# Routed experts: where the weight splits, the scatters and the row loads stand in each engine's order

## The chip, the cores and the metric

One Trainium2 core runs one program. The metric is the device time of one execution in microseconds (us), the median of the runs shown. A difference is read beside the spread of those runs, 1527.41 to 1528.28 us.

## The reference

A block of three residual stages on `x` of 2048 tokens x 128 features, all in float32:

```
x = x + 0.5 * ffn(layernorm(x))
x = x + attention(layernorm(x))          # 16 heads of 64, causal, low-rank k and v
x = x + 0.5 * ffn(layernorm(x))          # the same weights as the first

ffn(x):
    shared = mean over 2 experts of  gelu(x @ sW1 + sb1) @ sW2 + sb2
    gates  = x @ rW + rb                          # 8 experts
    top 2 of 8 gates per token, softmax over the two -> share
    moe    = sum over the two chosen experts of share * (gelu(x @ W1[e] + b1[e]) @ W2[e] + b2[e])
    return shared + moe                           # 128 -> 512 -> 128
```

The change touches the two ffn stages alone.

## The kernel before, in words

**Units.** An ffn works in units of 512 tokens with one expert. Units 0 to 7 (`SHARED` = 8) are the two shared experts on four groups of 512 tokens. Units 8 to 22 (`ROUTED` = 15, `NU` = 23 in all) are routed: tokens are sorted by expert, and each routed unit is 512 rows of the sorted list, all of one expert. Every product is made in three passes of a high and a low float32r part (hi x hi, hi x lo, lo x hi). So one unit is, on TensorE, a first layer of 4 x 3 matmuls of 512 columns (lines 1255 to 1257) and a second layer of 4 x 3 (lines 1327 to 1329). ScalarE takes each of the four hidden blocks through Gelu twice (lines 757 and 758, float32 and rounded), and VectorE subtracts the two for the low part (line 926).

**The route.** VectorE works out each token's two experts (`choices`), TensorE counts tokens by expert (`route`, lines 1335 to 1342), VectorE makes of it each token's place in the sorted list (`first_places`, `place_u` for the first choice, and `other_places` for the second choice and each unit's expert). GpSimd then writes all 4096 rows (2 choices of 2048 tokens) with 32 indirect DMAs of 128 rows to `x_sorted` in DRAM (`scatter_x`, line 635).

**One routed unit.** The sync engine's queue (SP) loads the expert's split weights (1 MB, from `w_split`) into one of four slots, its biases, and the 512 sorted rows (258 KB) into one of three buffers `xs` (`load_unit`, lines 389 to 410). TensorE turns the rows into columns (`turn_rows`, line 1352, into bank 4), ScalarE rounds them (`round_rows`, line 746), VectorE subtracts for the low part (`split_rows_of`, line 967, which also takes the row numbers `row_u`), then the first layer may start. After the second layer VectorE adds the bias (`take_output`, line 978), TensorE turns the result back (`turn_output`, line 1362, into bank 5), VectorE copies it to a ring `y_tok` of two buffers (`copy_tokens`, line 951), and GpSimd scatters it with 4 indirect DMAs of 128 rows to `y_parts` in DRAM (`scatter_y`, line 644). When all units are scattered, SP loads `y_parts` back (`load_back`) and VectorE adds it, weighted by the shares, to the residual (line 902).

**The weight splits,** in the first ffn only: for each of the 8 routed experts ScalarE rounds W1 (`round_w1`, line 736), VectorE rounds W2 and subtracts for W1's low part (`split_weights`, lines 1081 and 1083), and GpSimd subtracts for W2's low part (`lo_w2`, line 625). They go after units 0, 1, 2, 3, 5, 7, 8 and 9 (`SPLIT_AT`). SP saves each split to `w_split` in DRAM (`save_split`), from which both ffns load. Experts 4 to 7 are split into two buffers that are free only once an earlier split is saved (`split_before`).

**The order of the work** is written out by hand on each engine; waits are semaphores, and each engine goes through its own list in order. In the kernel before:

- TensorE, unit u: first layer of u; the route after unit 1's first layer (`ROUTE_AT` = 1); turn the rows of unit u + 1; return the sum of the shared experts of a group of tokens (`return_shared`, after units 4, 6, 8 and 10); second layer of u - 1; turn the output of u - 2. The second layers of units 6 and 7 therefore stand behind the turning of the first two routed units' rows.
- ScalarE: the eight Gelus of u, a weight round, the rounding of the rows of u + 1. VectorE: the four subtractions of u, the places after u = 0 and u = 1, a weight split, the subtraction of the rows of u + 1, the output of u - 1, the copy of u - 2.
- GpSimd, first ffn: W2's low parts of the shared experts and of experts 0 and 1, then `scatter_x` with the low parts of experts 2 to 5 between its 32 DMAs (`LOW_AFTER`), then experts 6 and 7, then `scatter_y` of the 15 units.
- SP: `load_units` waits for all places and for the whole of `scatter_x`, then goes unit by unit: weights, biases, rows; from the third unit on, in the first ffn, it saves one of the late splits behind each unit's loads. The weights of a unit wait until the unit four before it (its slot) is done (`y_added`); the rows until the rows three before are turned and split.

The lines of `load_unit` that order the loads:

```
if f == 0: sp.wait_ge(w_saved[S + min(i, E - 1)], 16)
if before is not None: sp.wait_ge(y_added, f * NU + before + 1 + CR_YA)
e = sp.value_load(expert_u[0:1, i:i + 1], ...)
```

## Time and profile before

| | |
|---|---|
| median of 3 runs | 1527.64 us (1527.41 to 1528.28) |
| the profiled execution | 1525.76 us, of which the span from first to last instruction is 1523.8 us |
| busy in the span | TensorE 1312.7 us (86%), VectorE 1134.9 (74%), ScalarE 1019.9 (67%), GpSimd 427.4 (28%) |
| first ffn | from the start to about 258 us |
| attention | about 258 to 1311 us |
| second ffn | about 1311 us to the end |
| mean granted TensorE clock | 0.936 |

The page's row of the granted clock in 40 slices of the span (tenths of full speed, 9 is 90% or more), under the busy tenths of TensorE and GpSimd:

```
PE    7825982889999999999999999999999998858981
POOL  4641555530220212203203113022120300271553
PEclk 8957997779999999999999999999999999789996
```

A slice is 38 us. The busy shares say which engine works; in a kernel with stages one looks at each stage by itself, for what its waits end on.

### The profile page before, as it was taken

What the parts mean: (1) busy time and instruction counts of PE and PEld (TensorE: products, weight loads), DVE (VectorE), ACT (ScalarE), POOL (GpSimd) and SP (SyncE); (2) the same over time, 40 slices, a digit from 0 to 9 for tenths busy, and PEclk for the clock granted to TensorE, in tenths of its full rate; (3) what the DMA queues carried; (4) which work ended last, traced back from release to release, by engine and by line L of the source; (5) the groups of instructions that cost most, each with busy time, mean ns of one, the idle gap of its engine ahead of it and who ended that gap; (6) DMA issues with size and microseconds to landing.
All of it is one profiled execution on the core that took longest, in us unless ns stands there. A gap on an engine that the chain in (4) does not pass through costs nothing. (4 is left out here: it accounts for less than half of the span.)

```text
span 1523.8 us, 20591 instructions
## 1 busy us (share of the span) xinstructions
PE 1312.7 (86%) x6142; PEld 919.6 (60%) x6142; DVE 1134.9 (74%) x2447; ACT 1019.9 (67%) x2052; POOL 427.4 (28%) x423
## 2 busy tenths in 40 slices
PE   7825982889999999999999999999999998858981
PEld 5624772456666666665665666666666565646771
DVE  6914664778889789798798888978969877645663
ACT  4714761367787777867868778787786786555770
POOL 4641555530220212203203113022120300271553
PEclk8957997779999999999999999999999999789996
DMA  8535652110101101101011010110110101125543
GB/s 301 197 116 190 227 174 65 28 31 17 39 14 41 36 14 41 31 17 46 9 39 43 9 39 18 37 40 11 42 35 12 41 12 67 40 71 189 194 158 92
DMA packets 81518, 107.45 MB, mean 71 GB/s; under 512 B 24217, under 2 KB 65875, under 8 KB 73970
## 3 DMA queue, kind: packets, MB, share of 16 engines
q1 hardware_dynamic: 75520, 97.69, 21.8%
q0 software_dynamic: 5888, 8.46, 1.7%
q8 instruction: 49, 0.80, 0.2%
q14 instruction: 61, 0.50, 0.1%
HBM read 62.63 MB, written 27.74 MB: 59 GB/s over the span
## 5 line engine op out<-in xcount | busy, mean ns | idle before, releaser
L1181 DVE TENSOR_TENSOR w_hi<-hbuf,w_hi 128x512 fp32r<-128x512 f32 (+3 forms) x640 | 418.7, 655 | 99.1 <-ACT w_hi L825 57.2
L823 ACT ACTIVATE hbuf<-bank 128x512 f32<-128x512 f32 (+3 forms) x640 | 343.4, 537 | 209.9 <-PE bank L1483 100.0
L825 ACT ACTIVATE w_hi<-bank 128x512 fp32r<-128x512 f32 (+3 forms) x640 | 340.9, 533 | 0.0
L1118 DVE TENSOR_REDUCE max_part<-bank 128x1 f32<-128x512 f32 x384 | 260.9, 683 | 23.8 <-PE bank L1435 20.7
L644 POOL DMA_INDIRECT y_parts<-xn,row_u x120 | 117.1, 976 | 137.0 <-DVE xn L951 108.9
L1115 DVE CUSTOM_DVE_ANT_0 bank<-bank,mask_qk 128x128 f32<-128x128 f32 (+3 forms) x256 | 125.2, 492 | 32.6 <-PE bank L1435 32.1
L685 POOL TENSOR_TENSOR k_cross_B<-qk_stage,k_rows_B 64x512 fp32r<-64x512 f32 x32 | 42.1, 1316 | 376.8 <-ACT k_rows_B L774 376.7
L1505 PE MATMUL bank<-w_hi,w_lo 128*65 128x512 f32 (+1 forms) x320 | 127.5, 398 | 17.2 <-DVE w_hi L1181 16.1
L1435 PE MATMUL bank<-w_lo,w_hi 65*128 65x512 f32 (+2 forms) x320 | 139.3, 451 | 1.5 <-DVE max_part L1118 1.0
L1482 PE MATMUL bank<-w_hi,w_lo 67*128 67x512 f32 (+1 forms) x320 | 125.3, 392 | 10.2 <-ACT w_hi L825 6.4
L757 ACT ACTIVATE hbuf<-bank,bias_cols 128x512 f32<-128x512 f32 x120 | 84.1, 701 | 74.7 <-issue 66.0
L1482 PE MATMUL bank<-q_rows_B,k_rows_B 128*128 128x512 f32 (+1 forms) x320 | 127.1, 397 | 2.5 <-DMA q_rows_B<-max_lo 1.1
L1505 PE MATMUL bank<-w_hi,v_B 128*65 128x512 f32 (+1 forms) x320 | 121.8, 381 | 7.0 <-DVE w_hi L1181 6.8
L685 POOL TENSOR_TENSOR xnT_lo<-qk_stage,w_lo 64x512 fp32r<-64x512 f32 x32 | 41.1, 1284 | 304.6 <-ACT qk_stage L782 304.3
L1435 PE MATMUL bank<-k_rows_B,q_rows_B 128*128 128x512 f32 (+2 forms) x320 | 121.5, 380 | 1.0
L1483 PE MATMUL bank<-xnT_hi,xnT_lo 128*128 128x512 f32 (+1 forms) x320 | 118.5, 370 | 0.0
L1483 PE MATMUL bank<-q_cross_B,k_cross_B 128*128 128x512 f32 (+1 forms) x320 | 116.8, 365 | 0.0
L1506 PE MATMUL bank<-w_hi,w_lo 128*65 128x512 f32 (+1 forms) x320 | 115.8, 362 | 0.0
L1507 PE MATMUL bank<-w_hi,w_lo 128*65 128x512 f32 (+1 forms) x320 | 115.8, 362 | 0.0
L1507 PE MATMUL bank<-w_hi,v_B 128*65 128x512 f32 (+1 forms) x320 | 114.9, 359 | 0.0
L1506 PE MATMUL bank<-w_hi,v_B 128*65 128x512 f32 (+1 forms) x320 | 114.8, 359 | 0.0
L926 DVE TENSOR_TENSOR q_rows_B<-hbuf,q_cross_B 128x512 fp32r<-128x512 f32 x96 | 67.6, 711 | 51.3 <-ACT q_cross_B L758 51.3
(216 smaller groups left out, 2781.5 us busy)
## 6 DMA issues: line engine op xcount, KB each, us to landing
w_hi<-w_split SPq DMA_DIRECT2D x17, 1024.0 KB
w_lo<-w_split SPq DMA_DIRECT2D x15, 1024.0 KB, 4.8
xnT<-x_sorted SPq DMA_DIRECT2D x30, 258.0 KB, 5.1
w_split<-split SPq DMA_DIRECT2D x6, 1024.0 KB, 7.8
qk_stage<-in_L_ffn_W SPq DMA_DIRECT2D x16, 256.0 KB, 5.8
qk_stage<-y_parts SPq DMA_DIRECT2D x16, 256.0 KB, 4.8
xnT_lo<-w_lo SPq DMA_DIRECT2D x8, 512.0 KB, 4.9
xnT_hi<-w_hi SPq DMA_DIRECT2D x8, 512.0 KB, 6.5
```

The costliest lines, as they stand in the source:

```text
L644: pool.indirect_dma_start(y_parts, bass.IndirectOffsetOnAxis(row_u[:, i, a:a + 1], 0), y_tok[i % 2][:, a, :], None, bounds_check=TOP * T - ...
L823: act.activation(prob[:, n % 2, 0:width], bank[n % 2][:, 0:width], ACT.Exp, scale=SCALE)
L825: act.activation(prob_hi[:, n % 4, 0:width], bank[n % 2][:, 0:width], ACT.Exp, scale=SCALE)\
L1115: dve.tensor_tensor_reduce(src, src, mask_qk[:, BANK - width:BANK], 1.0, -BIG, ALU.add, ALU.max, max_part[:, i, part:part + 1]).then_inc(m ...
L1118: dve.reduce_max(max_part[:, i, part:part + 1], src, axis=AX.X).then_inc(mx_read, 1)
L1181: dve.tensor_tensor(prob_lo[:, n % 2, 0:width], prob[:, n % 2, 0:width], prob_hi[:, n % 4, 0:width].bitcast(F32), ALU.subtract).then_inc(p ...
L1435: pe.matmul(dst[:, 0:width], q_rows[h][rows, i * P:(i + 1) * P], k_rows[h][rows, part * BANK:part * BANK + width], start=True, stop=True). ...
L1482: pe.matmul(dst[:, 0:width], k_rows[h][rows, keys], q_rows[h][rows, queries], start=True, stop=False)
L1483: ins = pe.matmul(dst[:, 0:width], k_cross[h][:, keys], q_cross[h][:, queries], start=False, stop=not diagonal)
L1505: pe.matmul(dst, hi, prob_hi[:, n % 4, cols], start=j == 0, stop=False)
L1506: pe.matmul(dst, lo, prob_hi[:, n % 4, cols], start=False, stop=False)
L1507: pe.matmul(dst, hi, prob_lo[:, n % 2, cols], start=False, stop=j == GQ * g + GQ - 1).then_inc(pv_mm, 1)
```

## The change

- Unit order on TensorE: the route follows the first layer of unit 0. The second layer of a shared unit follows the next unit's first layer, and that of unit 7 and all of `return_shared` are done before any rows are turned. The rows of a routed unit are turned two units ahead (the first two before unit 8), and the output of u - 2 is turned ahead of the rows of u + 2, both between first and second layer.
- VectorE makes the first choice's places before unit 0's subtractions and the rest after them; it makes W2's low parts of the routed experts too. ScalarE and VectorE split weights after units 1, 2, 3, 4, 6, 7, 8 and 9. GpSimd keeps the shared experts' parts and otherwise only scatters.
- SP: the weights of the first two routed units, and two late saves, go ahead of the wait for `scatter_x`; then three units' rows, and from there each unit's rows are loaded ahead of the weights of the unit before it. The wait for the weights moves from VectorE's row subtraction to TensorE's first layer.
- `y_tok` has four buffers.

```diff
-    ROUTE_AT = 1
...
-    RETURN_AT = {4: [0], 6: [1], 8: [2], 10: [3]}
+    RETURN_AT = {4: [0], 5: [1], 7: [2]}
+    Y_RING = 4
     EARLY = 4
-    SPLIT_AT = [0, 1, 2, 3, 5, 7, 8, 9]
-
-    LOW_AFTER = {6: S + 2, 10: S + 3, 18: S + 4, 28: S + 5}
...
-        y_tok = [xn[:, i * GQ:(i + 1) * GQ, :] for i in range(2)]
+        y_tok = [xn[:, i * GQ:(i + 1) * GQ, :] for i in range(Y_RING)]
...
-            def load_unit(f, i):
+            def load_weights(f, i):
...
+            def load_rows(f, i):
                 if f * ROUTED + i >= XS:
...
             def load_units(f):
                 sp.wait_ge(placed, 3 * f + 3)
-                sp.wait_ge(x_scattered, 16 * TOP * TILES * (f + 1))
                 if f == 0:
                     sp.wait_ge(b_saved, 16)
-                for i in range(ROUTED):
-                    load_unit(f, i)
-                    e = S + EARLY + i - 2
-                    if f == 0 and i >= 2 and e < ALL:
+                for i in range(2):
+                    load_weights(f, i)
+                if f == 0:
+                    for e in range(S + 4, S + 6):
                         save_split(e)
+                sp.wait_ge(x_scattered, 16 * TOP * TILES * (f + 1))
+                for i in range(XS):
+                    load_rows(f, i)
+
+                for i in range(2, ROUTED):
+                    if i > XS and i + 1 < ROUTED:
+                        load_rows(f, i + 1)
+                    load_weights(f, i)
+                    if i == XS:
+                        load_rows(f, i)
+                        load_rows(f, i + 1)
+                    if f == 0 and 3 <= i < 5:
+                        save_split(S + 3 + i)
 
             def load_back(f):
-                for i in range(ROUTED - 2, ROUTED):
-                    sp.wait_ge(y_scattered[i % 2], scatters_of(f, i))
+                for i in range(ROUTED - Y_RING, ROUTED):
...
-                        if f == 0 and k * TILES + a + 1 in LOW_AFTER:
-                            lo_w2(LOW_AFTER[k * TILES + a + 1])
...
-            for e in range(S, S + 2):
-                lo_w2(e)
             scatter_x(0)
             second_choice(0)
-            for e in range(S + E - 2, ALL):
-                lo_w2(e)
             for i in range(ROUTED):
                 scatter_y(0, i)
...
+                    if u == SHARED - 1:
+                        round_rows(0)
+                        round_rows(1)
+                    if SHARED <= u < NU - 2:
+                        round_rows(u + 2 - SHARED)
 
...
                 choices(f)
-                for u in range(NU + 2):
+                first_places(f)
+                for u in range(NU):
                     n = f * NU + u
-                    if u < NU:
-                        for ht in range(HT):
-                            dve.tensor_tensor(h_lo[u % 2][:, ht, :], hbuf[:, u % 2 * HT + ht, :],
-                                              h_hi[u % 2][:, ht, :].bitcast(F32), ALU.subtract).then_inc(h_split, 1)
+                    for ht in range(HT):
+                        if ht == HT // 2 and u - 2 >= SHARED:
+                            copy_tokens(f, u - 2 - SHARED)
+                        dve.tensor_tensor(h_lo[u % 2][:, ht, :], hbuf[:, u % 2 * HT + ht, :],
+                                          h_hi[u % 2][:, ht, :].bitcast(F32), ALU.subtract).then_inc(h_split, 1)
                     if u == 0:
-                        first_places(f)
-                    if u == 1:
                         other_places(f)
                     if u == SHARE_AT:
                         shares(f)
+                    if 1 <= u != SHARED:
+                        take_output(f, u - 1)
+                    for g in RETURN_AT.get(u, []):
+                        add_back(f, g)
                     if f == 0:
                         for e in split_after(u):
                             split_weights(e)
-                    if SHARED <= u + 1 < NU:
-                        split_rows_of(f, u + 1 - SHARED)
-                    if 1 <= u < NU + 1:
-                        take_output(f, u - 1)
-                    for g in RETURN_AT.get(u, []):
-                        add_back(f, g)
-                    if u - 2 >= SHARED:
-                        copy_tokens(f, u - 2 - SHARED)
+                    if u == SHARED - 1:
+                        take_output(f, u)
+                        add_back(f, GROUPS - 1)
+                        split_rows_of(f, 0)
+                        split_rows_of(f, 1)
+                    if SHARED <= u < NU - 2:
+                        split_rows_of(f, u + 2 - SHARED)
+                copy_tokens(f, ROUTED - 2)
+                take_output(f, NU - 1)
+                copy_tokens(f, ROUTED - 1)
...
-                if i >= 2:
-                    dve.wait_ge(y_scattered[i % 2], scatters_of(f, i - 2))
-                dve.tensor_copy(y_tok[i % 2].rearrange("p a c -> p (a c)"), bank[5][:]).then_inc(y_tok_copied, 1)
+                if i >= Y_RING:
+                    dve.wait_ge(y_scattered[i % Y_RING], scatters_of(f, i - Y_RING))
+                dve.tensor_copy(y_tok[i % Y_RING].rearrange("p a c -> p (a c)"), bank[5][:]).then_inc(y_tok_copied, 1)
...
-                dve.wait_ge(slot_loaded[slot_of(SHARED + i)], loads_of(f, SHARED + i))
...
-                hi, lo, w2_hi, _ = parts(split_at(e))
+                hi, lo, w2_hi, w2_lo = parts(split_at(e))
                 dve.tensor_copy(w2_hi, w2_raw(e)).then_inc(w2_hi_routed, 1)
                 dve.wait_ge(w1_hi_ready, e + 1)
                 dve.tensor_tensor(lo, w1_raw(e), hi.bitcast(F32), ALU.subtract).then_inc(w1_lo_routed, 1)
+                dve.wait_ge(w2_hi_routed, e - S + 1)
+                dve.tensor_tensor(w2_lo, w2_raw(e), w2_hi.bitcast(F32), ALU.subtract).then_inc(w2_lo_routed, 1)
...
+                        pe.wait_ge(slot_loaded[slot_of(u)], loads_of(f, u))
...
-                for u in range(NU + 2):
-                    if u < NU:
-                        first_layer(u)
-                    if u == ROUTE_AT:
+                for u in range(SHARED):
+                    first_layer(u)
+                    if u == 0:
                         route()
-                    if SHARED <= u + 1 < NU:
-                        turn_rows(u + 1 - SHARED)
+                    else:
+                        second_layer(u - 1)
                     for g in RETURN_AT.get(u, []):
                         return_shared(g)
-                    if 1 <= u < NU + 1:
+                second_layer(SHARED - 1)
+                return_shared(GROUPS - 1)
+                turn_rows(0)
+                turn_rows(1)
+                for u in range(SHARED, NU):
+                    first_layer(u)
+                    if u - 2 >= SHARED:
+                        turn_output(u - 2 - SHARED)
+                    if u + 2 < NU:
+                        turn_rows(u + 2 - SHARED)
+                    if u > SHARED:
                         second_layer(u - 1)
-                    if SHARED <= u - 2 < NU:
-                        turn_output(u - 2 - SHARED)
+                turn_output(ROUTED - 2)
+                second_layer(NU - 1)
+                turn_output(ROUTED - 1)
```

(ScalarE's and VectorE's calls of `round_rows` and `split_rows_of` move alike.)

## Rows read from the trace of the kernel before

**Rows 1.** Windows by stage: TensorE, weight load, VectorE, ScalarE, GpSimd, PEclk, DMA, GB/s.
```profile
24.50:73.80 49.30, 45.27 (x194) 35.08 (x194) 43.68 (x88) 38.73 (x66) 25.49 (x21) 0.92 0.70 229
73.80:108.70 34.90, 5.09 (x17) 4.21 (x17) 5.44 (x8) 3.90 (x7) 20.43 (x18) 0.56 0.32 106
108.70:148.50 39.80, 23.44 (x96) 18.22 (x95) 19.22 (x29) 17.18 (x29) 2.53 (x2) 0.79 0.53 178
148.50:238.90 90.40, 82.73 (x397) 65.92 (x396) 57.52 (x99) 62.15 (x107) 47.66 (x49) 1.00 0.55 182
...
1355.50:1378.40 22.90, 5.27 (x17) 4.26 (x17) 3.06 (x6) 3.47 (x6) 10.29 (x9) 0.63 0.40 138
1378.40:1492.30 113.90, 102.61 (x491) 81.50 (x490) 72.66 (x124) 77.82 (x134) 47.96 (x49) 1.00 0.51 169
```

**Rows 2.** SP's waits, 24 to 110 us: us in total, times, longest.
```profile
SPq L396 <- DMA x_sorted<-x_rows,place_u: 31.3, 1, 31.3
```

**Rows 3.** TensorE's timeline after the first gap: start, length, [idle before <-releaser].
```profile
103.61 1.11 PE L1352 MATMUL bank<-ident,xnT 128*128 128x128 f32 x4 [29.81 <-DMA xnT<-x_sorted]
...
104.95 0.63 PE L1328 MATMUL bank<-q_rows_B,w_hi 128*128 128x512 f32 x1
```

**Rows 4.** VectorE's timeline, 120 to 121 us.
```profile
120.58 0.43 DVE L1081 CAST split<-qk_stage 128x512 fp32r<-128x512 f32 x1 [5.45 <-DMA w_split<-split]
```

**Rows 5.** TensorE's timeline of one routed unit, 155 to 163 us.
```profile
155.75 0.50 PE L1255 MATMUL bank<-xnT_hi,w_hi 128*128 128x512 f32 x1 [0.56 <-DVE xnT_lo L967]
...
158.62 0.60 PE L1352 MATMUL bank<-ident,xnT 128*128 128x128 f32 x4
158.97 0.48 PE L1327 MATMUL bank<-k_cross_B,w_lo 128*128 128x512 f32 x1
...
161.84 0.60 PE L1362 MATMUL bank<-ident,raw 128*128 128x128 f32 x4
163.01 0.50 PE L1255 MATMUL bank<-xnT_hi,w_lo 128*128 128x512 f32 x1 [0.58 <-DVE xnT_lo L967]
```

**Rows 6.** TensorE's timeline around the route, 29 to 34 us.
```profile
29.44 0.39 PE L1255 MATMUL bank<-xnT_hi,w_lo 128*128 128x512 f32 x1
...
33.15 0.23 PE L1338 MATMUL bank<-chosen_b,earlier_b 128*128 128x136 bf16 x1
```

**Rows 7.** VectorE's timeline from the choices to the first split, 28 to 37 us.
```profile
28.76 0.17 DVE L1010 TENSOR_TENSOR stat<-stat 128x16 f32<-128x16 f32 x1
...
33.96 0.19 DVE L1038 TENSOR_TENSOR gate<-bank,limits 128x32 f32<-128x32 f32 x1 [0.94 <-PE bank L1340]
...
36.10 0.18 DVE L1031 CAST place_u<-place_f 128x16 uint32<-128x16 f32 x1
36.19 0.42 DVE L1081 CAST split<-qk_stage 128x512 fp32r<-128x512 f32 x1
36.52 0.68 DVE L1083 TENSOR_TENSOR split<-qk_stage,split 128x512 fp32r<-128x512 f32 x1
```

**Rows 8.** Line 635, first ffn: ns min/median/max, first and last start, idle.
```profile
L635 POOL DMA_INDIRECT x_sorted<-x_rows,place_u x32: 954/959/1475, 46.8 to 94.4; - x32
...
  issue: 9.1, 32
```

**Rows 9.** The same scatters of line 635 in the second ffn.
```profile
L635 POOL DMA_INDIRECT x_sorted<-x_rows,place_u x32: 954/958/1466, 1323.0 to 1364.0; - x32
```

**Rows 10.** SP's timeline: the first load of sorted rows.
```profile
98.71 0.43 SPq L409 DMA_DIRECT2D xnT<-x_sorted  x1
```

**Rows 11.** VectorE's timeline: the first rows' subtraction.
```profile
105.48 0.68 DVE L967 TENSOR_TENSOR xnT_lo<-bank,xnT_hi 128x512 fp32r<-128x512 f32 x1
```

**Rows 12.** VectorE's timeline at the end: the copy of the third last unit.
```profile
1489.79 0.67 DVE L951 COPY xn<-bank 128x512 f32<-128x512 f32 x1
```

**Rows 13.** GpSimd's timeline at the end: first scatter of the third last unit.
```profile
1491.24 0.98 POOL L644 DMA_INDIRECT y_parts<-xn,row_u  x1 [1.77 <-DVE xn L951]
```

**Rows 14.** SP's timeline at the end: the load of the scattered outputs.
```profile
1507.52 4.75 SPq L429 DMA_DIRECT2D qk_stage<-y_parts  x8
```

More of the change, by code:

```diff
@@ L302, in macaron_kernel @@
         y_tok_mm, y_tok_copied = sem("y_tok_mm"), sem("y_tok_copied")
-        y_scattered = [sem(f"y_scattered_{i}") for i in range(2)]
+        y_scattered = [sem(f"y_scattered_{i}") for i in range(Y_RING)]
         y_back_loaded = [sem(f"y_back_loaded_{g}") for g in range(GROUPS)]
@@ L333, in split_after, with wait_split @@
             return [S + e for e in range(E) if SPLIT_AT[e] == u]
-        def wait_w1_lo(engine, e):
+        def wait_split(engine, e):
             if e < S:
                 engine.wait_ge(w1_lo_ready, e + 1)
+                engine.wait_ge(w2_lo_ready, e + 1)
             else:
                 engine.wait_ge(w1_lo_routed, e - S + 1)
+                engine.wait_ge(w2_lo_routed, e - S + 1)
         def scatters_of(f, i):
-            return 16 * GQ * (f * sum(j % 2 == i % 2 for j in range(ROUTED)) + i // 2 + 1)
+            return 16 * GQ * (f * sum(j % Y_RING == i % Y_RING for j in range(ROUTED)) + i // Y_RING + 1)
         def loads_of(f, u):
@@ L619, in lo_w2 @@
             def lo_w2(e):
-                if e < S:
-                    pool.wait_ge(w2_hi_ready, e + 1)
-                else:
-                    pool.wait_ge(w2_hi_routed, e - S + 1)
+                pool.wait_ge(w2_hi_ready, e + 1)
                 _, _, hi, lo = parts(split_at(e))
@@ L956, in split_rows_of @@
                 dve.wait_ge(xs_rounded, m + 1)
-                dve.wait_ge(slot_loaded[slot_of(SHARED + i)], loads_of(f, SHARED + i))
                 if i == 0:
                     dve.wait_ge(placed, 3 * f + 3)
-                if f and i < 2:
-                    dve.wait_ge(y_scattered[i], scatters_of(0, ROUTED - 1 - (ROUTED - 1 - i) % 2))
+                if f and i < Y_RING:
+                    dve.wait_ge(y_scattered[i], scatters_of(0, ROUTED - 1 - (ROUTED - 1 - i) % Y_RING))
                 dve.wait_ge(xs_loaded[i % XS], 16 * (sum(j % XS == i % XS for j in range(ROUTED)) * f + i // XS + 1))
```

45 lines of the change are left out of this document (21 added, 24 removed).

## The prediction, made before the changed kernel was run

> **What bounds the kernel now.** I read the row of 40 slices first: TensorE is busy 9 tenths and more through attention, and weakest at two places, one in each ffn. The windows view, cut at those places, gives the stages [rows 1] (its columns: length, then busy us of TensorE, TensorE's weight loads, VectorE, ScalarE and GpSimd, then clock, DMA share and rate). In the first ffn there are four: the shared experts (24.5 to 73.8 us, TensorE 45.3 busy of 49.3); a gap (34.9 us, TensorE busy 5.1, GpSimd 20.4); a stretch of stalls (39.8 us, 23.4 busy, clock 0.79); and a steady part (90.4 us, 82.7 busy, clock 1.00). The second ffn has the gap (22.9 us, 5.3 busy) and a routed part of 113.9 us with 102.6 busy. In the gap TensorE's timeline shows who is late: 29.81 us idle, released by the load of the sorted rows [rows 3], and the queue's waits say that SP stood 31.3 us on the scatter that writes them [rows 2]. So the chain is route, places, 32 scatters, load, turn, round, subtract, first layer. In the stretch of stalls VectorE stands 5.45 us on the save of an earlier split before it can round the next one [rows 4]. In the steady part a unit takes 163.01 - 155.75 = 7.26 us, and TensorE waits 0.56 to 0.58 us at its end for the subtraction of the rows just turned [rows 5]. At the end of each ffn GpSimd still has three units' scatters to write before the load back.
>
> The sums are made on the profiled execution: span 1523.8 us, 1525.76 us in all, so 1.96 around it; the median of the runs is 1.9 above that execution.
>
> **Rows of the first ffn, ready earlier.** The route takes the place of unit 1's first layer: 29.44 instead of 33.15, 3.7 us earlier [rows 6]. The choices, whose last operation is at 28.76 [rows 7], don't hold it. VectorE's first place operation followed the route by 33.96 - 33.15 = 0.81, and from it to the end of `place_u` (36.10 + 0.18) passed 2.32 [rows 6, 7]. So the places are there at 29.44 + 0.81 + 2.32 = 32.6, and GpSimd, with no split ahead, starts at 32.8 instead of 46.8 [rows 8]. In the second ffn, where nothing stands between the scatters, first to last start took 41.0 us [rows 9], 1.32 each: 0.96 for one and 9.1/32 = 0.28 before it [rows 8]. In the first ffn it was 47.6 with four splits between. VectorE has more to do beside it now, so I take 43.5: last start 76.3. From last start to the issue of the first rows' load it was 98.71 - 94.4 = 4.3 [rows 8, 10], with unit weights, biases and a late wait in it, which now stand ahead; bounds 1.3 (one scatter) and 4.3, I take 2.4: 78.7. The load lands 103.61 - 98.71 = 4.9 later (83.6), and from there to the end of the subtraction it is 105.48 + 0.68 - 103.61 = 2.55 [rows 3, 10, 11]: 86.2, plus 0.75 because the second unit's rows are turned and rounded between. First routed unit at 87.0 instead of 108.7: **21.7 us**.
>
> Is anything else late by then? TensorE has the rest of the shared stage: 45.3 us were busy to 73.8, the second layers of units 6 and 7 and the returns (5.1 us busy in the gap) follow: done near 80. VectorE had 43.7 busy of the 49.3, and gets six further subtractions for W2 in that stretch, 6 x 0.68 = 4.1 [rows 1, 7]; it ends near 79 to 81, before the rows land at 83.6, but with 3 us to spare only. SP now has two late saves ahead of its wait for the scatter; they need splits that VectorE makes after units 6 and 7, near 77. Where this is later than 78.7 the rows slip one to one; bound 0 to +8.
>
> **Routed stage of the first ffn.** One layer takes 158.62 - 155.75 = 2.87 us and the turning of four blocks 158.97 - 158.62 = 0.35 [rows 5]. A steady iteration is first layer, output turned, rows turned, second layer: 2 x 2.87 + 2 x 0.35 = 6.44, taken as 6.4, since the rows are turned two units ahead and the wait of 0.56 goes. What could be late next: GpSimd needs 4 x 1.28 + 0.8 = 5.9 for a unit's scatters, ScalarE about 62.15/12.45 = 5.0 and VectorE 57.52/12.45 = 4.6 a unit (90.40/7.26 = 12.45 units) [rows 1, 5, 8]. All below 6.4, GpSimd closely. Bounds for the iteration: 6.1 (transposes hidden) and 7.26 (as before). The stage: first iteration 3.2 (no second layer), second 6.1 and a wait of 2.8 (bank 4 is free only when the rows before are subtracted, and VectorE has a split of 0.42 + 0.68 + 0.68 ahead of that), 11 x 6.4 = 70.4, the last two 6.1 each (no rows to turn), 4.5 for the last second layer and its turns, and a cold start of 1.9: the matmul just after the gap took 0.63 against 0.39 [rows 3, 6], some 8 of them. Sum 101.1, against 238.9 - 108.7 = 130.2 [rows 1]: **29.1 us**. In it lies the whole stretch of stalls: the two late saves that VectorE waited for are issued 30 to 40 us earlier. If that cover fails, 5.45 [rows 4] and more come back.
>
> **Second ffn.** The route gains 3.5, the stretch of the scatters costs 1.0: last start 1364.0 - 2.5 = 1361.5 [rows 9]; with the same 2.4 + 4.9 + 2.55 + 0.75 the first routed unit starts at 1372.1 instead of 1378.4: **6.3**. The stage, without splits (wait 1.2 instead of 2.8, which is 0.35 + 0.7 of turning and subtracting), is 99.5 against 113.9: **14.4**.
>
> **Tail, twice.** TensorE's end E was 1492.3 [rows 1]. The third last unit's copy was at 1489.79 and ended 0.67 later [rows 12], 0.78 before its first scatter at 1491.24, E - 1.1; it had waited 1.77 for that copy [rows 13]. The load back came 1507.52 - 1491.24 = 16.3 later [rows 13, 14]: twelve scatters and their landing. Now the copy stands between the subtractions of the unit two later, not behind them, and the ring of four lets it go: first scatter at E - 4.7, load back E + 11.6 instead of E + 15.2: **3.6** each, bounds 0 and 4.
>
> Moved at no cost: weights of units 0 and 1 ahead of the scatter wait run under the scatters (DMA share 0.32 in the gap [rows 1]); rows ahead of weights move the latter some microseconds in a queue that is half idle (0.51 to 0.55); the wait for weights on TensorE replaces VectorE's at the same landing. If a load came late each would cost its landing, up to 4.9. GpSimd's splits moved to VectorE are hidden under TensorE, as counted above.
>
> The scatters are where a page bears on the sum. The trace first: a scatter takes 0.954 at its fastest, 1.475 at its slowest, the median next to the fastest [rows 8, 9]. The Trainium skill, SBUF — State Buffer, section "SBUF: two separate sides", says that VectorE and GpSimd share ports under an exclusive lock, and that VectorE's two-port operations hold up the descriptors that GpSimd writes for its DMAs; by that rule all 32 scatters, now beside a busy VectorE, would be stretched. The medians bear it out for few scatters only; what it would give is rival C.
>
> **Sum.** First ffn 21.7 + 29.1 + 3.6 = 54.4, second 6.3 + 14.4 + 3.6 = 24.3, together 78.7. 1525.8 - 78.7 = 1447.1; with the 1.9 to the median **1449 us**.
>
> **The rivals.**
> A, the forecast; own range 1434 (iteration 6.1, rows' wait 1.3) to 1460 (saves slip, waits stay): 0.74.
> B, the unit still takes 7.26, because GpSimd's or VectorE's turn becomes the bound in place of the row subtraction: 22 iterations x 0.86 = 19, 1468 us. For it: GpSimd has only 0.5 to spare. Against: nothing else in the trace has a period of 7.26. 0.10.
> C, every scatter takes as long as the slowest: 31 x (1.475 - 0.954) = 16 us for each ffn [rows 8, 9], less the 2.5 and 1.0 counted, and landing in the rows' start one to one: +13.6 + 13 = 1476. Against: in the shared stage VectorE was busy 43.7 of 49.3 already. 0.07.
> D, the change doesn't bring the rows early as it says: the two late saves stand in SP's queue ahead of the scatter wait and hold it, or VectorE ends the shared stage late: +8, 1457. For it: only 2 to 3 us to spare. 0.06.
> E, slower: the regrouped TensorE order lets the clock fall, and the routed stages run at the lower of its two levels (1.2 instead of 2.4 GHz). Place: the 24 matmuls of each of 30 routed units. Price: 0.63 - 0.39 = 0.24 each [rows 3, 6], 5.8 us a unit, 174 in all: 1449 + 174 = 1623. From 78.7/5.8 = 14 units on it is slower than before. Against: the granted clock was 1.00 in both routed parts with more idle time than there will be [rows 1]. 0.03.
>
> **How the numbers follow.** The time is A's, 1449. The range goes from 1434 to 1476: it takes in A, B, D and C up to its value, and leaves out E and some of A's and C's ends. This kernel's runs tell 0.2% (3 us) from no change. Faster takes A to D (0.97) less 0.01 for a sum of mishaps that ends near no change: faster 0.96, same 0.01, slower 0.03.
>
> **What would show it.** Right: first scatter of rows near 33 us, first rows' load near 79, first routed unit near 87; iterations of 6.4 with no wait for the subtraction; no VectorE wait of 5 us on a saved split; load back 11.6 after TensorE's end. Wrong: a period above 7 (B, and the releaser in TensorE's waits names the engine), mean scatters of 1.3 us and more (C), SP waiting on a split instead of the scatter (D), a granted clock well under 1 in the routed parts (E). I am least sure of the clearance between the end of the shared stage and the rows' landing.

## The result and the profile after

The changed kernel takes 1439.32 us (median of 4 runs, 1438.13 to 1441.48) against 1527.53 us before in the same comparison: ratio 0.9426, 95% interval 0.9412 to 0.9439, 88 us less. The forecast was 1449. The profiled execution took 1441.48 us, span 1439.7; against the 1525.76 of before that is 84.3 less, where the sum had 78.7. Of the 9.7 us between forecast and median, 5.6 lie between the forecast for the profiled execution (1447.1) and its time; the other 4.1 are that execution's place among the runs, which the forecast put 1.9 below their median and which was 2.2 above it.

The stages of after, by the windows view (columns as in [rows 1]):

```profile
24.00:75.30 51.30, 48.87 (x221) 37.95 (x219) 47.14 (x100) 42.19 (x71) 34.56 (x33) 0.98 0.91 301
75.30:85.20 9.90, 2.52 (x13) 1.90 (x13) 2.90 (x5) 0.60 (x1) 2.92 (x1) 0.62 0.92 310
85.20:106.20 21.00, 18.93 (x78) 15.03 (x77) 14.39 (x26) 17.27 (x30) 0.80 (x1) 0.85 0.61 187
106.20:187.00 80.80, 79.81 (x393) 65.58 (x391) 57.62 (x100) 61.75 (x106) 51.00 (x53) 1.00 0.60 201
1306.99:1313.15 6.16, 2.89 (x15) 1.84 (x14) 2.90 (x5) 0.60 (x1) 1.37 (x1) 0.74 0.88 274
1313.15:1411.70 98.55, 97.33 (x470) 79.73 (x468) 69.10 (x121) 78.00 (x134) 50.96 (x53) 0.98 0.56 184
```

The gap has shrunk from 34.9 to 9.9 us in the first ffn and from 22.9 to 6.2 in the second. The routed part of the second ffn is 97.3 us busy of 98.6: TensorE bounds it alone. GpSimd's work in a routed stage is what it was ([rows 1]: 47.7 and 48.0; now 51), but its scatters of the rows now run beside the shared stage (34.6 busy in the first window).

One routed unit on TensorE, which answers to [rows 5] (start, length, instruction, and in brackets the idle time before it):

```profile
125.46 0.40 PE L1267 MATMUL bank<-xnT_hi,w_hi 128*128 128x512 f32 x1
...
128.23 0.60 PE L1375 MATMUL bank<-ident,raw 128*128 128x128 f32 x4
128.67 0.60 PE L1365 MATMUL bank<-ident,xnT 128*128 128x128 f32 x4
129.03 0.47 PE L1340 MATMUL bank<-k_cross_B,w_lo 128*128 128x512 f32 x1
...
131.90 0.39 PE L1267 MATMUL bank<-xnT_hi,w_lo 128*128 128x512 f32 x1
```

131.90 - 125.46 = 6.44 us for a unit, and no bracket in it: the wait of 0.56 to 0.58 us of [rows 5] is gone.

The start of the rows, which answers to [rows 2, 3, 6, 7, 8, 9, 10]: TensorE's route, VectorE's last step of the first places, GpSimd's scatters in the first ffn (ns min/median/max, first and last start), SP's wait (total us, times, longest) and load, TensorE's first rows and first routed matmuls, and the scatters of the second ffn.

```profile
27.84 0.23 PE L1351 MATMUL bank<-chosen_b,earlier_b 128*128 128x136 bf16 x1
...
30.79 0.17 DVE L1041 CAST place_u<-place_f 128x16 uint32<-128x16 f32 x1
...
L644 POOL DMA_INDIRECT x_sorted<-x_rows,place_u x32: 955/960/1497, 31.3 to 73.8; - x32
...
SPq L409 <- DMA x_sorted<-x_rows,place_u: 3.0, 1, 3.0
...
78.45 0.93 SPq L409 DMA_DIRECT2D xnT<-x_sorted  x2
...
81.78 1.12 PE L1365 MATMUL bank<-ident,xnT 128*128 128x128 f32 x4 [4.23 <-DMA xnT<-x_sorted]
84.47 1.09 PE L1365 MATMUL bank<-ident,xnT 128*128 128x128 f32 x4 [1.58 <-DVE xnT_lo L977]
85.21 0.78 PE L1267 MATMUL bank<-xnT_hi,w_hi 128*128 128x512 f32 x1
85.79 0.63 PE L1268 MATMUL bank<-xnT_lo,w_hi 128*128 128x512 f32 x1
...
L644 POOL DMA_INDIRECT x_sorted<-x_rows,place_u x32: 954/959/1451, 1262.7 to 1304.4; - x32
```

Of SP's 31.3 us on the scatter 3.0 are left, of TensorE's 29.81 us on the first rows 4.23. In the second ffn the first rows land just as TensorE is ready for them: it turns them at 1309.81, 0.12 us after its work before, and its weight load shows a wait of 0.36 us for them. The first routed matmul is at 85.21 us instead of 108.73.

With these the account of the two profiled executions, step by step:

| step | forecast, us less | measured, us less |
|---|---|---|
| first ffn, start to first routed unit | 21.7 | 108.73 - 85.21 = 23.5 |
| its routed stage | 29.1 | 130.2 - (186.97 - 85.21) = 28.4 |
| its tail, TensorE's end to load back | 3.6 | 15.1 - (198.18 - 186.97) = 3.9 |
| attention | 0 | 0.6 |
| second ffn, first shared to first routed unit | 6.3 | 67.45 - (1313.15 - 1254.53) = 8.8 |
| its routed stage | 14.4 | 113.9 - (1411.65 - 1313.15) = 15.4 |
| its tail, and the end | 3.6 | 15.2 - (1422.85 - 1411.65) = 4.0, less 0.6 at the end |
| sum | 78.7 | 84.0 |

### The profile page after: what moved, and what is told of

Same layout as the page of the kernel before. It is cut to its first block, busy times and chain, and to the rows that moved or that the text cites. A ratio compares the mean times of both kernels' runs of the same rounds, so it can differ in the third digit from the quotient of the medians.

```text
span 1439.7 us, 20587 instructions
## 1 busy us (share of the span) xinstructions
PE 1304.4 (91%) x6142; PEld 916.8 (64%) x6142; DVE 1130.8 (79%) x2455; ACT 1020.1 (71%) x2052; POOL 419.1 (29%) x415
## 4 chain that ended last, share of the span: by engine, by line
PE 64%; DVE 9%; issue 7%; ACT 7%; POOL 6%; DMA 5%; SPq 1%; POOLq 0%; DVEq 0%; ACTq 0%
PE bank L1528 7%; PE bank L1458 7%; PE bank L1530 7%; PE bank L1529 7%; PE bank L1505 6%; PE bank L1506 6%; POOL x_sorted L644 4%; PE bank L1431 4%; DMA sums<-raw 3%; DVE w_hi L1193 2%; PE bank L1436 2%; PE bank L1267 2%; PE bank L1542 2%; PE bank L1268 2%; ACT w_hi L830 2%
## 5 line engine op out<-in xcount | busy, mean ns | idle before, releaser
L828 ACT ACTIVATE hbuf<-bank 128x512 f32<-128x512 f32 (+3 forms) x640 | 343.1, 536 | 208.6 <-PE bank L1506 99.5
```

Of the source, the lines that this page charges most:

```text
L828: act.activation(prob[:, n % 2, 0:width], bank[n % 2][:, 0:width], ACT.Exp, scale=SCALE)
```

## The experiments

All kernels are the changed one with one thing undone or added; their times are compared with its 1439.3. The kernel before took 1525.1 to 1525.9 in these comparisons (1527.5 above), so differences under 3 us say little unless a row shows them; reckoned by the ratios, the losses below come out up to 1.5 us different.

**The rows one unit ahead.**

```
                 turn_rows(0)
-                turn_rows(1)
...
-                    if u + 2 < NU: turn_rows(u + 2 - SHARED)
+                    if u + 1 < NU: turn_rows(u + 1 - SHARED)
```

(and alike on ScalarE and VectorE). Expected: 

> The changed kernel with the rows turned, rounded and subtracted one unit ahead instead of two; all else as changed. Theory: the 6.42 us period comes from the rows no longer standing between the last Gelu and the next first layer; with one unit ahead ScalarE can round them only after the eight Gelus of the unit before, so the period goes back to 7.2 to 7.5 us and about 13 iterations in each ffn lose 0.8 to 1.0 each: 1439 + 22 = 1461 us (1457 to 1466), TensorE waiting some 0.6 us a unit for the row subtraction. Rival: the period fell because of the output turned between the layers and the ring of four; then the time stays within 4 us of 1439.

Measured: 1502.22 us (ratio to before 0.9833, 0.9810 to 0.9855), three times the loss expected, period 8.25. VectorE's and TensorE's timelines of one unit:

```profile
148.20 0.75 DVE L986 TENSOR_SCALAR raw<-bank,bias_cols 128x512 f32<-128x512 f32 x1 [0.24 <-PE bank L1340]
148.87 0.15 DVE L971 SCALAR_TENSOR_TENSOR row_u<-xnT,unfilled 128x4 uint32<-128x4 uint32 x1
148.94 0.68 DVE L975 TENSOR_TENSOR xnT_lo<-bank,xnT_hi 128x512 fp32r<-128x512 f32 x1
...
149.72 0.47 PE L1265 MATMUL bank<-xnT_hi,w_lo 128*128 128x512 f32 x1 [1.56 <-issue]
```

The rows' subtraction stands behind the output of the unit before, which waits for the second layer's last matmul. The change had moved the output ahead of the rows on VectorE; that costs nothing two units ahead, and a full second layer one unit ahead. So this run has an order that neither kernel has, rows one unit ahead and behind the output, and both theories missed its time. The next one parts the two.

**One unit ahead, rows before the output.**

```
-                    if 1 <= u != SHARED: take_output(f, u - 1)
+                    if 1 <= u < SHARED: take_output(f, u - 1)
...
                     if SHARED <= u < NU - 1: split_rows_of(f, u + 1 - SHARED)
+                    if u > SHARED: take_output(f, u - 1)
```

Expected: 

> As the run with the rows one unit ahead (1502 us, period 8.25), but in the routed units VectorE subtracts the rows before it takes the output of the unit before, as in the kernel before the change. Theory: of the 1.83 us that the period rose there, 1.0 came from the rows standing behind the output, which waits for the second layer, and only 0.83 from the rows being rounded behind the last Gelu; so the period is 7.2 to 7.3 and the time 1439 + 26 x 0.83 + 2 = 1463 us (1458 to 1470). Rival: the output turned between the two layers, not VectorE's order, makes one unit ahead so dear: the period stays at 8 or more and the time near 1500.

Measured: 1468.61 us (0.9626, 0.9609 to 0.9643). TensorE's first matmuls of two units:

```profile
139.03 0.47 PE L1267 MATMUL bank<-xnT_hi,w_lo 128*128 128x512 f32 x1 [0.59 <-issue]
146.28 0.47 PE L1267 MATMUL bank<-xnT_hi,w_hi 128*128 128x512 f32 x1 [0.59 <-issue]
```

7.25 us and a wait of 0.59 us, as before (0.56 and 0.58 in [rows 5]), with the output still turned between the layers and the ring of four. So the period comes from the rows two ahead, as the prediction had it, worth 29 us here, and the rival falls.

**Weights in front of each unit's rows.**

```
-                for i in range(XS): load_rows(f, i)
+                for i in range(2): load_rows(f, i)
                 for i in range(2, ROUTED):
-                    if i > XS and i + 1 < ROUTED: load_rows(f, i + 1)
                     load_weights(f, i)
+                    load_rows(f, i)
...
```

Expected: 

> The changed kernel with each unit's weights loaded in front of its rows, from the third unit on (the first two units' weights still ahead of the wait for the scatter). Theory: a unit's weights wait for the slot of four units before, which comes free only at the start of the second next first layer; rows queued behind them land some 7.5 us into an iteration that wants them at 2.9, so the rows turned two ahead make TensorE wait 4 us in each of 11 iterations of both ffns: period 9.5 to 11 us, 1439 + 90 = 1530 us (1500 to 1550), no faster than the kernel before. Rival: the loads had about 7 us of slack in the kernel before, so their order costs nothing: 1439 to 1445.

Measured: 1588.29 us, slower than before by 4% (1.0404, 1.0378 to 1.0430). SP's issue of weights, biases and rows, TensorE's timeline behind them, and a window of one period (columns as above):

```profile
141.65 0.34 SPq L399 DMA_DIRECT2D w_lo<-w_split  x1
142.17 0.33 SPq L401 DMA_DIRECT2D bias_cols<-b_cols  x1
142.61 0.38 SPq L409 DMA_DIRECT2D xnT<-x_sorted  x1
...
142.64 0.60 PE L1371 MATMUL bank<-ident,raw 128*128 128x128 f32 x4
147.35 1.12 PE L1361 MATMUL bank<-ident,xnT 128*128 128x128 f32 x4 [4.11 <-DMA xnT<-x_sorted]
148.12 0.78 PE L1336 MATMUL bank<-q_cross_B,w_hi 128*128 128x512 f32 x1
148.69 0.63 PE L1337 MATMUL bank<-q_rows_B,w_hi 128*128 128x512 f32 x1
...
139.90:153.40 13.50, 9.39 (x34) 7.46 (x33) 4.69 (x8) 5.33 (x9) 3.91 (x4) 0.75 0.31 105
```

The mechanism is the theory's: the weights wait for a slot, the rows behind them land at 147.3, and TensorE stands some 4 us (4.11 here) in a unit. The time was above its bounds for a reason it had left out: the wait pulls the granted clock to 0.75, and the second layer behind it runs its twelve matmuls at 0.63 us (148.12 to 153.4, 5.25 us instead of 2.87), so a unit takes 13.5 us. This is the rival E of the prediction on a small scale, and the closest that a regrouping came to it. The loads' slack in the kernel before was no slack for rows wanted a unit earlier.

**W2's low parts back on GpSimd.**

```
+    LOW_AFTER = {8: S, 12: S + 1, 17: S + 2, 21: S + 3, 29: S + 4}
...
-                dve.tensor_tensor(w2_lo, w2_raw(e), w2_hi.bitcast(F32), ALU.subtract).then_inc(w2_lo_routed, 1)
...
+                        if f == 0 and k * TILES + a + 1 in LOW_AFTER: lo_w2(LOW_AFTER[k * TILES + a + 1])
```

Expected: 

> The changed kernel with W2's low parts of the routed experts back on GpSimd, five of them between the 32 scatters of the first ffn (after the 8th, 12th, 17th, 21st and 29th), three behind. Theory: GpSimd's chain of scatters sets the first routed unit, and each part of 1.68 us delays it in full: first routed unit of the first ffn at 85.2 + 8 to 9 = 94 us, 1439 + 9 = 1448 us (1446 to 1451), second ffn unchanged. Rival: TensorE's shared stage or SP's saves set that moment, and the parts are hidden: within 3 us of 1439.

Measured: 1451.07 us (0.9513, 0.9497 to 0.9529), 11.8 more. GpSimd's scatters, what GpSimd did behind them, and TensorE's first rows:

```profile
L649 POOL DMA_INDIRECT x_sorted<-x_rows,place_u x32: 954/1034/1479, 31.3 to 81.0; - x32
...
81.94 2.96 POOL L621 TENSOR_TENSOR stat<-euler,stat 128x16 f32<-128x16 f32 x1
84.85 1.26 POOL L638 TENSOR_TENSOR split<-qk_stage,split 128x512 fp32r<-128x512 f32 x1
...
92.03 1.12 PE L1372 MATMUL bank<-ident,xnT 128*128 128x128 f32 x4 [12.69 <-DMA xnT<-x_sorted]
```

The last scatter starts 7.1 us later (81.0 for 73.8) and the first routed unit 10.2 later (95.46), a little more than the theory had. The rest is rival D of the prediction: the second late save stands ahead of the rows in SP's queue and waits for its low part, which GpSimd finishes at 86.1 behind the scatters and an operation of 2.96 us; the rows' load goes out only then, at 86.6, and takes 5.4 us behind that save instead of 3.3. So with the parts on GpSimd the changed order of SP would be a trap; with them on VectorE it is none. The rival of this run falls: nothing hides the parts.

**A ring of two.** `Y_RING = 2`. Expected: 

> The changed kernel with two y_tok buffers instead of four. Theory: the tail of each ffn (TensorE's end to load back, 15.1 to 11.2 us) was shortened by where the copy stands in VectorE's order, and the scatters of a unit, 5.1 us in a period of 6.4, are done before the copy two units later asks for the buffer: no change, 1439 (1437 to 1441). Rival, as the prediction's words on the tail have it: it is the ring that lets the copy go; then 3.6 us come back in each ffn, 1446, with VectorE's copy waiting for a scatter.

Measured: 1437.12 us (0.9415, 0.9399 to 0.9430), no slower; no wait of VectorE for a scatter in its trace, and the load back 195.89 us from a TensorE end of 184.7, 11.2 as with four. The ring contributed nothing.

**The copies at the end of VectorE's list of a unit.**

```
-                        if ht == HT // 2 and u - 2 >= SHARED: copy_tokens(f, u - 2 - SHARED)
...
                         split_rows_of(f, u + 2 - SHARED)
+                    if u - 2 >= SHARED: copy_tokens(f, u - 2 - SHARED)
```

Expected: 

> The changed kernel with VectorE's copy of the output of two units before at the end of its list of a unit, as before the change, not between the second and third subtraction. Theory: the copy's place sets the tail: it comes 3 to 4 us later at the end, load back 13.5 to 15 us after TensorE's end instead of 11.2, and the period stays at 6.4: 1439 + 6 = 1445 us (1442 to 1448). Rival: the tail is set by the ring or by GpSimd's twelve scatters alone: within 1.5 us of 1439.

Measured: 1444.64 us (0.9465, 0.9448 to 0.9483), 5.3 more; TensorE's end to load back is 13.5 us in both ffns, and the last second layer itself ends 0.6 later after the last first layer, as the output waits for the copy. GpSimd's first scatter of the third last unit in the second ffn and SP's load back (the rows that answer to [rows 13, 14]), in the changed kernel:

```profile
1406.53 0.97 POOL L651 DMA_INDIRECT y_parts<-xn,row_u  x1 [1.15 <-DVE xn L962]
...
1422.85 6.04 SPq L441 DMA_DIRECT2D qk_stage<-y_parts  x8
```

and in this one:

```profile
1409.93 0.98 POOL L651 DMA_INDIRECT y_parts<-xn,row_u  x1 [0.93 <-DVE xn L962]
...
1426.25 5.52 SPq L441 DMA_DIRECT2D qk_stage<-y_parts  x8
```

Twelve scatters follow without a break in both. In the changed kernel they begin 5.1 us before TensorE's end (1411.65), here 2.8 before it (1412.7): the 2.3 by which the load back is later. Counted from the last unit's first layer, the load back comes 24.8 us later in this run, as before the change (24.8 and 24.9), and 21.8 later in the changed kernel and with the ring of two. So the tail's gain of 3.0 us is the place of the copies, not the ring. The other 0.9 of the table's 3.9 has only moved into the stage, as TensorE now ends 10.6 instead of 9.7 us after that first layer.

**The route after unit 1.** The route behind the first layer of unit 1, the places behind the subtractions of units 0 and 1.

```
-                    if u == 0: route()
-                    else: second_layer(u - 1)
+                    if u == 1: route()
+                    if u: second_layer(u - 1)
```

Expected: 

> The changed kernel with the route behind the first layer of unit 1 and the places behind the subtractions of units 0 and 1, as before the change. Theory: rows are ready that much later; the place of the route moves from 27.8 us to about 32, so the first routed unit starts 4 to 5 us later in the first ffn and 3.5 to 4.5 in the second: 1439 + 8.5 = 1448 us (1445 to 1450). Rival: the end of the shared stage on TensorE sets the first routed unit in the second ffn (it showed no wait for rows there), so only the first ffn loses: 1443.

Measured: 1444.56 us (0.9464, 0.9448 to 0.9480), 5.2 more, between the two, below the theory's bounds. The trace has both ffns losing: the first scatter starts at 36.30 instead of 31.27, the first rows' load at 82.03 instead of 78.45 and the first routed unit at 88.16 instead of 85.21; in the second ffn it comes 63.1 us after the first shared unit instead of 58.6. That is 3.0 and 4.5: the rival falls. In the first ffn 2 of the 5 us were not felt, since from the last scatter's start to the load of the rows 2.9 us passed here and 4.6 in the changed kernel's trace.

**The first weights behind the scatter.**

```
-                for i in range(2): load_weights(f, i)
...
                 for i in range(XS): load_rows(f, i)
-                for i in range(2, ROUTED):
+                for i in range(ROUTED):
```

Expected: 

> The changed kernel with the weights of the first two routed units loaded behind the wait for the scatter and behind three units' rows. Theory: they are issued some 3.5 us after the rows and land 5 to 7 us later, just after the first layer wants them: 1.5 to 3 us later in the first ffn, 1.5 to 2 in the second: 1439 + 4 = 1443 us (1440.5 to 1445). Rival: the late saves that compete with the scatter's landing gain by it and the weights are still in time: 1437 to 1439.

Measured: 1446.04 us (0.9478, 0.9458 to 0.9498), 6.7 more, above both. TensorE's waits, first and second ffn (total us, times, longest):

```profile
PE bank L1265 <- DMA bias_cols<-b_cols: 3.1, 1, 3.1
...
PE bank L1265 <- DMA bias_cols<-b_cols: 3.9, 1, 3.9
```

3.1 + 3.9 = 7.0 is the loss. The theory let the weights land 5 to 7 us after their issue; weights and biases were there after 87.67 - 80.23 = 7.4 us and 7.0. The profile names the biases, as they were issued last. TensorE waits for one semaphore that counts both loads, so which of the two landed last is not shown.

**Three additions, alone and together.** Unread matmuls in TensorE's waits ahead of the first routed unit:

```
                 second_layer(SHARED - 1)
+                keep_warm(12, 0)
                 return_shared(GROUPS - 1)
+                keep_warm(2 if f else 34, 0)
                 turn_rows(0)
+                keep_warm(12, 0)
                 turn_rows(1)
```

Expected: 

> The changed kernel with matmuls that nobody reads (bf16, 256 columns) in TensorE's waits between the last shared unit and the first routed one: 12 behind the second layer of unit 7, 34 (second ffn: 2) behind the return of the shared sum, 12 between the first two turnings. Theory: the first layer of unit 8, which ran 7 of its 12 matmuls at 0.63 us instead of 0.39, runs at the higher clock: 1.5 to 2 us less in each ffn, 1439 - 3.5 = 1435.5 us (1434 to 1437). Rival: these matmuls delay the turning of rows by as much, or the clock falls nevertheless: 1438 to 1441.

Measured: 1439.08 us (0.9424, 0.9405 to 0.9443), no change. TensorE's timeline:

```profile
84.79 1.47 PE L1274 MATMUL bank<-ident,ident_b 128*128 128x256 bf16 x12
86.53 0.63 PE L1365 MATMUL bank<-ident,xnT 128*128 128x128 f32 x4 [0.27 <-DVE xnT_lo L977]
86.91 0.48 PE L1267 MATMUL bank<-xnT_hi,w_hi 128*128 128x512 f32 x1
...
95.76 0.63 PE L1365 MATMUL bank<-ident,xnT 128*128 128x128 f32 x4 [2.07 <-DVE xnT_lo L977]
```

The first layer of unit 8 does run at 0.39 us (85.79 above had 0.63): it takes 2.82 us instead of 4.12, and unit 8 to unit 22 is 0.8 us shorter in each ffn (90.4 against 91.2, 87.1 against 87.9). The wait of 2.07 us behind it, which hangs on VectorE, is as long as ever. From the first rows' turning to the first layer it is 0.8 shorter too. The run's time does not show these 1.6 us an ffn. In the profiled execution the first rows were turned 5.65 us after their load's issue in the first ffn, against 3.33, with 1.28 us of waiting for the load behind the unread matmuls; why it took so long is open.

The second late save behind the first rows:

```
-                    for e in range(S + 4, S + 6): save_split(e)
+                    save_split(S + 4)
...
                 for i in range(XS): load_rows(f, i)
+                if f == 0: save_split(S + 5)
```

Expected: 

> The changed kernel with the second of the two late saves behind the loads of the first three units' rows. Theory: the step from the last scatter's start to the load of the rows took 4.65 us in the first ffn and 2.3 in the second, because 2 MB of saves shared the DMA engines with the scatter; with one save fewer it is 2.5 to 3.5 and the first routed unit starts 1 to 2 us earlier: 1439 - 1.5 = 1437.5 us (1436 to 1438.5). Rival: the scatter's landing does not depend on the saves: no change, 1438.5 to 1440.

Measured: 1436.43 us (0.9419, 0.9404 to 0.9433), as far below as expected, but not for the reason given: from last scatter start to load of rows passed 3.8 us here (4.2 with all three additions) where 2.5 to 3.5 were expected, 2.9 to 4.1 in nine other runs whose saves stood as in the changed kernel, 4.6 in the changed kernel's own trace. That step varies by itself in the first ffn. Of the 5.45 us between the two profiled executions 3.6 lie in attention (1052.8 against 1056.4), which the edit does not touch, and the interval holds no change. Undecided.

The splits after units 8 and 9 behind the rows, on ScalarE and VectorE:

```
-                        for e in split_after(u): split_weights(e)
+                        for e in split_after(u) if u < SHARED else []: split_weights(e)
...
                         split_rows_of(f, u + 2 - SHARED)
+                    if f == 0:
+                        for e in split_after(u) if u >= SHARED else []: split_weights(e)
```

Expected: 

> The changed kernel with the splits after units 8 and 9 behind the rounding and the subtraction of the rows, on ScalarE and VectorE. Theory: TensorE's wait of 2.07 us before the turning of the fourth rows (first ffn) was for a subtraction that stood behind a split of 1.7 us, and the clock fell in it (the second layer behind it took 3.8 instead of 2.6): 1439 - 2.5 = 1436.5 us (1435.5 to 1438). Rival: the two experts' weights then come late to their saves and loads, and a later unit waits for weights: 1439 to 1443.

Measured: 1439.85 us (0.9426, 0.9406 to 0.9447). The trace shows the wait gone (the fourth rows are turned with no bracket at 93.86, and unit 10 starts 11.5 us after unit 8, not 14.4), no unit waits for weights, and unit 22 starts 88.0 us after unit 8 instead of 91.2. The run's time does not show these 3 us: its runs lie between 1433 and 1441, and in the profiled one the second ffn's start to first routed unit took 61.1 instead of 58.6.

All three: expected: 

> The changed kernel with the unread matmuls in TensorE's waits, the second late save behind the rows and the splits of units 8 and 9 behind the rows, all together. Theory: each alone moved a wait by 1 to 3 us in its trace while the run's time stayed, because the next wait of the same start (rows landing, first subtraction, low clock) took its place; together they leave none, and the stretch from unit 8's to unit 22's first layer in the first ffn falls from 91.2 to 87.5, the time to 1434 us (1432 to 1437). Rival: what the runs differ by from one to the next, about 3 us, is all there is to see: 1437 to 1440.

Measured: 1436.19 us (0.9416, 0.9403 to 0.9429); unit 8 to unit 22 takes 172.41 - 85.29 = 87.1 us, close to the theory's 87.5, while the time is 3 us under the changed kernel's and its interval overlaps the other's. It is no proven improvement. The added matmuls also cost something here, as their run's rival had it: 34 of them last until 82.90 and the first rows are turned behind them with no wait, 4.89 us after their load's issue, where the run with the save alone turned them after 2.88.

## Why the prediction was right, and where it was not

- **What bounds it, and the period.** Right, and shown: forecast 6.44, measured 6.40 to 6.44, no wait for the subtraction, and with the rows one unit ahead (rows ahead of the output) 7.25 and the wait are back. Rival B needed GpSimd or VectorE to take over; neither did.
- **The start of the rows, first ffn.** 85.21 against a forecast of 87.0, from errors of both signs. The route was placed at 29.44, the slot of unit 1's first matmul; it came at 27.84, as unit 0's first layer began at 23.41 instead of 24.48 and had 7 matmuls of 0.59 us and more instead of 10. Neither belongs to the change: in the other runs that layer began anywhere from 22.2 to 24.2. These 1.6 us are luck, and so is that the errors cancel. The chain to `place_u` took 30.96 - 27.84 = 3.1, as forecast (0.81 + 2.32). The scatters took 42.6 from first to last start (43.5 forecast). Then a step was under-sized: from last start to the load 4.6, outside the bounds 1.3 to 4.3 (nine runs with the same saves had 2.9 to 4.1; in the second ffn 2.3, forecast 2.4).
- **The landing of the first rows.** This is the term that carries most of the 5.3 us by which the sum fell short. It was taken as 4.9 us, from a load that stood behind weights and biases in the queue [rows 3, 10]; alone in front it took 81.78 - 78.45 = 3.3 in the first ffn, and at most 1309.81 - 1306.73 = 3.1 in the second: 1.6 + 1.8 = 3.4 us. Nine other traces have 2.7 to 3.6 in the first ffn and twelve 2.8 to 3.0 in the second; behind a save it was 5.4 again (W2's low parts on GpSimd). The 5.65 and 4.89 with the unread matmuls stand apart.
- **Is anything else late by then?** "With 3 us to spare only" holds: VectorE ended the shared stage at 78.3 and the first rows came at 81.8. Rival D did not come: the late saves were issued at 69.7 and 75.1, ahead of the scatter's landing at 78.4. That it was near is seen where the parts are back on GpSimd.
- **The routed stages.** 101.8 against 101.1, and 98.5 against 99.5. The wait before the fourth unit's rows was there (2.07 against 2.8). The cold start was put at 1.9 us in each, 0.63 - 0.39 for each of 8 matmuls. The low clock was there, but the lengths of matmuls overlap: from start to start it is 0.43 against 0.23, 0.20 each, so a layer of 12 can lose 2.4 (2.87 became 5.25 with the weights in front), and this one lost 1.3. With it removed the stage was 0.8 us shorter, which is what the term was worth here; rival E's price was too high by the same count. The clock fell a second time behind the 2.07 us wait, which the sum had not.
- **The tail.** 3.9 and 4.0 against 3.6 in size, of which 0.9 only moved into the stage; in its cause half wrong. "The ring of four lets it go" is the step that failed: with two buffers nothing changes. The copy's place did it.
- **Moved at no cost.** That the first weights run under the scatters is right; late they cost 3.1 and 3.9 us in the two ffns, each within the "up to 4.9" for a late load. That the weights may stand behind the rows at no cost is right as well; the other order costs 149 us.
- **The scatters beside VectorE.** Rival C did not come: 9 of 32 scatters in the first ffn took over 1.15 us and 6 in the second; what all 32 took above the fastest is 4.0 and 2.7 us, against some 16 for the rival (whose second term should be 16 - 1.0 = 15, not 13). GpSimd's and VectorE's rows:

```profile
40.98 1.35 POOL L644 DMA_INDIRECT x_sorted<-x_rows,place_u  x1 [0.30 <-issue]
42.63 0.96 POOL L644 DMA_INDIRECT x_sorted<-x_rows,place_u  x1 [0.30 <-issue]
...
40.83 0.67 DVE L1093 TENSOR_TENSOR split<-qk_stage,split 128x512 fp32r<-128x512 f32 x1
...
42.02 1.94 DVE L933 TENSOR_TENSOR q_rows_B<-hbuf,q_cross_B 128x512 fp32r<-128x512 f32 x3
```

The first scatter starts 0.15 us into a subtraction of two operands in SBUF and is 0.39 longer than the shortest. The second starts in the last 0.07 us of one, lies beside two more, and is not stretched. The others follow the same pattern, but for the first of each ffn, which are a little longer: a start 0.01 us into such a subtraction (69.52) costs 0.54, 0.13 into it (62.70) 0.43, 0.29 into it (51.88) 0.27. A scatter that starts inside an addition with an operand in PSUM (1288.36) takes 0.96. So a scatter is held up at its start, until the subtraction that is running ends, and not by those that begin later. The Trainium skill, SBUF — State Buffer, section "SBUF: two separate sides", has the shared port pair held for the whole instruction by whichever starts first, a VectorE operation with two inputs in SBUF against a GpSimd operation that reads SBUF. The trace agrees, with these delays; that all 32 scatters would be stretched, as the prediction drew from it, did not follow.

What each part is worth, by undoing it alone: the rows two units ahead 29 us (undone with VectorE's order of before), GpSimd without splits 11.8, the first weights early 6.7, the copies' place 5.3, the early route 5.2, the ring nothing. That is 58 of 88, and such amounts need not add up. Two parts were not undone alone, the earlier late saves and the second layers of units 6 and 7 ahead of the gap. What went where they act is seen in the trace: VectorE's wait for saved splits [rows 4] is no longer among its waits, and unit 8 to unit 11 takes 106.21 - 85.21 = 21.0 us instead of 39.8.

## What to carry to other kernels

Take a stage's bound from the wait that ends last in each period, and move the work that this wait is for a whole period earlier on every engine at once; then look at the queue that feeds it, because an order of loads that was free for work one period ahead can cost more than the whole gain for work two ahead. Price a load by where it stands in its queue: the same rows took 4.9 us behind others and mostly 2.7 to 3.6 in front. A slow or cold stretch is worth what the waits behind it leave of it: here 0.8 of 1.3 us.

## What was not expected of the hardware

- A wait of 4.11 us in each unit was enough for TensorE's clock to be granted at 0.75 over the whole period, twelve matmuls behind it at 0.63 us, where the changed kernel with the same work and no wait has 1.00. A wait of 1.56 us in each unit (the rows one unit ahead) left the matmuls behind it at 0.47 for the first and 0.39 to 0.40 for the rest. A single wait of 2.07 us was followed by the lower level too, at once in the changed kernel and three matmuls later in the run with unread matmuls, whose layer before it had run at 0.39 to 0.50; first the changed kernel, then that run:

```profile
94.82 1.08 PE L1365 MATMUL bank<-ident,xnT 128*128 128x128 f32 x4 [2.07 <-DVE xnT_lo L977]
95.56 0.77 PE L1340 MATMUL bank<-q_cross_B,w_hi 128*128 128x512 f32 x1
96.13 0.63 PE L1341 MATMUL bank<-q_rows_B,w_hi 128*128 128x512 f32 x1
...
96.92 0.55 PE L1340 MATMUL bank<-q_cross_B,w_hi 128*128 128x512 f32 x1
97.26 0.63 PE L1341 MATMUL bank<-q_rows_B,w_hi 128*128 128x512 f32 x1
```

- Most of a GpSimd scatter is untouched by a busy VectorE: only its start waits for a subtraction that is already running, 0.54 us at most, as the rows above show.
- Attention, which the change does not touch, took between 1052.8 and 1056.9 us in the traces of these kernels: more than most of the last edits could have given.
